# A message-passing kernel: first-pass additions left in PSUM, messages split into two parts for the summing matmuls

### Which function is being tuned?

```python
# layer 0, "first pass" over the edges
msg = relu(x[src] + edge_attr)
agg = segment_sum(msg, dst)
h = x + (x + agg)
f = gelu(bn1(h) @ W1.T + b1) @ W2.T + b2
x = layernorm(x + bn2(h + f))
# layer 1, "second pass" over the edges
m = gelu((x[src] + edge_attr) @ W1m + b1m) @ W2m + b2m
agg = segment_sum(m, dst) / max(degree, 1)
u = gelu(agg @ W1u + b1u) @ W2u + b2u
out = layernorm(x + layer_norm(x + u))
```

### Which lines change?

The addition writes into the PSUM bank and no longer into SBUF. ScalarE applies relu from PSUM into a rounded high part (fp32r), and VectorE makes the low part, relu minus high part, from the same PSUM bank; TensorE sums both parts by fp32r matmuls. The PSUM bank is free for the next edge rows once the low part is made (`lo_made`), no longer once the addition is done. The rows of x lie in eight slots of their own (`m_a`), freed by the addition; before they lay in sixteen, freed by the sum. The parts have four slots. A few places in the tables of the pass's end move by a slot or so.

```diff
-                if n >= ROUND:
-                    pool.wait_ge(pair_summed, n - ROUND + 1)
-                gather(x, lambda g, u: src_p[:, u, g:g + 1], n)
+                if n >= RING_A:                                   # RING_A, PARTS = 8, 4
+                    pool.wait_ge(added, n - RING_A + 1)
+                gather(x, lambda g, u: src_p[:, u, g:g + 1], n, ma_sb, n % RING_A)
...
-            def move_edges(i, s):
+            def move_edges(i, s, left):                           # left is lo_made
                 act.wait_ge(e_in[s % ERING], e_used(i, s))
                 if not (known(i) and ROUND * i + s < 2):
-                    act.wait_ge(added, ROUND * i + s - 1)
+                    act.wait_ge(left, ROUND * i + s - 1)
                 act.copy(e_bank(s)[:], e_all[:, s % ERING, :]).then_inc(e_moved, 1)
 
-            def relu(i, s):
+            def relu_high(i, s):
                 act.wait_ge(added, ROUND * i + s + 1)
-                act.activation(m_sb[s], m_sb[s], ACT.Relu).then_inc(act_made, 1)
+                if not (known(i) and ROUND * i + s < PARTS):
+                    act.wait_ge(pair_summed, ROUND * i + s - PARTS + 1)
+                act.activation(part_hi(s)[:, :, 0:D], e_bank(s)[:].rearrange("p (t d) -> p t d", d=D), ACT.Relu
+                               ).then_inc(act_made, 1)
...
             def sums(i, s):
-                pe.wait_ge(act_made, ROUND * i + s + 1)
+                pe.wait_ge(lo_made, ROUND * i + s + 1)
...
-                for u in (2 * j, 2 * j + 1):
-                    last = tile_sums(bank[q % 2], sel[q % 2], s, u)
+                for t in range(2):
+                    u = 2 * j + t
+                    pe.matmul(bank[q % 2][:, 0:D + 2], sel[q % 2][:, u, :], part_hi(s)[:, t, 0:D + 2],
+                              start=(u == 0), stop=False, skip_group_check=True)
+                    last = pe.matmul(bank[q % 2][:, 0:D], sel[q % 2][:, u, :], part_lo(s)[:, t, 0:D],
+                                     start=False, stop=(u == TILES - 1), skip_group_check=True)
...
-            def add_edges(i, s):
+            def add_edges(i, s, in_place, done):
                 dve.wait_ge(e_moved, ROUND * i + s + 1)
-                dve.wait_ge(m_in[s], m_used(i))
-                dve.tensor_tensor(m_sb[s], e_bank(s)[:].rearrange("p (t d) -> p t d", d=D), m_sb[s], ALU.add
-                                  ).then_inc(added, 1)
+                dve.wait_ge(m_in[s % RING_A], m_used(i, s))
+                e, m = e_bank(s)[:].rearrange("p (t d) -> p t d", d=D), ma_sb[s % RING_A]
+                dve.tensor_tensor(e if in_place else m, e, m, ALU.add).then_inc(done, 1)
+
+            def relu_low(i, s):
+                dve.wait_ge(act_made, ROUND * i + s + 1)
+                dve.scalar_tensor_tensor(out=part_lo(s)[:, :, 0:D], in0=e_bank(s)[:].rearrange("p (t d) -> p t d", d=D),
+                                         scalar=0.0, in1=part_hi(s)[:, :, 0:D].bitcast(F32),
+                                         op0=ALU.max, op1=ALU.subtract).then_inc(lo_made, 1)
...
             def first_pass(i, s):                                 # VectorE
                 if not known(i) or i * ROUND + s < M:
-                    add_edges(i, s)
+                    add_edges(i, s, True, added)
+                earlier = (i, s - 1) if s else (i - 1, ROUND - 1)
+                if not known(i) or 0 <= ROUND * earlier[0] + earlier[1] < M:
+                    relu_low(*earlier)
```

More of the change, by code:

```diff
@@ L20 @@
 PAIRS = TILES // 2
+RING_A, PARTS = 8, 4
 GROUP = TILES * P
@@ L53 @@
 LAST_A = dict(
[L54 to L59, removed]
+    xc=(None, None, -10, -3, -2), h=(None, None, -9, -1, 1), f=(None, None, -9, -1, 1), z1=(None, None, -9, -1, 1),
+    d0=(None, None, -8, NO, NO), d1=(None, None, -7, NO, NO), d2=(None, None, -6, NO, NO),
+    g=(None, None, -7, 0, 2), z2=(None, None, -7, 0, 3), t=(None, None, -5, 1, 4), u=(None, None, -5, 1, 4),
+    uT=(None, None, -5, 1, 5), st=(None, -13, -3, 2, 6), dev0=(None, -12, -3, NO, NO), dev1=(None, -11, -2, NO, NO),
+    x1=(None, -11, -2, 3, 8), x1T=(None, -11, -2, 4, 7), x1Ts=(None, -9, -1, 4, 7), y0=(None, -9, 0, 6, 8),
+    y1=(None, -9, 2, NO, NO), yr=(None, -7, 7, 9, 11), xa=(None, -9, 12, 13, 14), xb=(None, -8, 12, 13, 14),
     degrees=(NO, NO, NO, 15, 16), xab=(None, -6, 12, 13, 14), y=(None, -4, 7, 9, 11))
@@ L199, in build, with part_hi, part_lo @@
                  for s in range(ERING)]
+        with ExitStack() as first:
+            m_a = first.enter_context(nc.sbuf_tensor("m_a", [P, RING_A, 2, D + 4], F32))
+            parts = first.enter_context(nc.sbuf_tensor("parts", [P, PARTS, 2, 2, D + 4], F32R))
         m_all = sb("m_all", [P, ROUND, 2, D + 4])
+        assert RING_A + 2 * PARTS == ROUND
         m_sb = [m_all[:, s, :, 0:D] for s in range(ROUND)]
+        ma_sb = [m_a[:, s, :, 0:D] for s in range(RING_A)]
+        def part_hi(s):
+            return parts[:, s % PARTS, 0, :, :]
+        def part_lo(s):
+            return parts[:, s % PARTS, 1, :, :]
         with ExitStack() as first:
@@ L274, in message_slot @@
         def message_slot(e, i):
-            return m_all[:, 6 * e + i, :, 0:chunks[R + e][1]]
+            return m_all[:, i, :, 0:chunks[R + e][1]]
         def message_rows(e, i, half):
@@ L285, in tiles_a @@
             n0 = chunks[c][0] - R * CHUNK
-            h, xc, f, u = (message_slot(e, i) for i in range(4))
+            h, xc, f, u = (message_slot(e, i) for i in ((0, 1, 2, 3), (6, 5, 7, 8))[e])
             x1, xa, xb = (m_all[:, i, e:e + 1, 0:D] for i in (12, 13, 14))
-            return Tiles_a(xt_x[:, :, n0:n0 + chunks[c][1]], h, xc, f, f, u, x1, xc, message_rows(e, 4, 1), xa, xb)
+            return Tiles_a(xt_x[:, :, n0:n0 + chunks[c][1]], h, xc, f, f, u, x1, xc, m_all[:, (4, 9)[e], 1:2, 0:D], xa, xb)
         def degree_rows(c):
@@ L300, in tiles_b @@
             g2 = m_all[:, 6 * e + 1:6 * e + 3, :, 0:chunks[c][1]]
-            return Tiles_b(message_slot(e, 0), g2, message_rows(e, 3, 0), message_rows(e, 3, 1), message_rows(e, 4, 0),
+            return Tiles_b(message_slot(e, 6 * e), g2, message_rows(e, 3, 0), message_rows(e, 3, 1), message_rows(e, 4, 0),
                            message_rows(e, 4, 1), message_rows(e, 5, 0), some_x[:, n0:n0 + chunks[c][1]])
@@ L338, in build @@
             sem, ("sel_made", "pair_summed", "sum_copied", "sum_turned", "acc_done"))
+        lo_made = sem("lo_made")
         waited = sem("waited")
-        gen_go, gen_added, gen_rel, gen_sel, gen_seg, gen_copied, gen_turned, gen_acc = map(
-            sem, ("gen_go", "gen_added", "gen_rel", "gen_sel", "gen_seg", "gen_copied", "gen_turned", "gen_acc"))
+        gen_go, gen_first, gen_added, gen_rel, gen_sel, gen_seg, gen_copied, gen_turned, gen_acc = map(
+            sem, ("gen_go", "gen_first", "gen_added", "gen_rel", "gen_sel", "gen_seg", "gen_copied", "gen_turned", "gen_acc"))
         (xt_in, a_h, a_xc, a_f, a_z1, a_g, a_z2, a_t, a_u, a_uT, a_rs, a_x1, a_x1T, a_x1Ts, a_xab, a_y, a_yr, a_clear,
@@ L410, in e_used_again, with m_used, m_used_again @@
             return each * (2 * i) + each * (s // ERING + 1) + 16 * (M // ERING)
[L412 to L416, removed]
+        def m_used(i, s):
+            return 32 * (ROUND // RING_A) * i + 32 * (s // RING_A + 1)
+        def m_used_again(i, s):
+            return 32 * i + 32 + (32 * (M // RING_A) if s < RING_A else 0)
         def ez_used(i, q):
@@ L555, in _, with gather @@
         def _(pool):
-            def gather(table, sources, n):
+            def gather(table, sources, n, to, slot):
                 g, j = divmod(n, PAIRS)
@@ L560, in gather @@
                     pool.indirect_dma_start(
-                        out=m_sb[n % ROUND][:, t, :], out_offset=None, in_=table,
+                        out=to[slot][:, t, :], out_offset=None, in_=table,
                         in_offset=bass.IndirectOffsetOnAxis(ap=sources(g, u), axis=0),
-                    ).then_inc(m_in[n % ROUND], 16)
+                    ).then_inc(m_in[slot], 16)
             pool.iota(iota_i[:], pattern=[[1, WIN]], base=0, channel_multiplier=0).then_inc(consts_made, 1)
@@ L574, in _ @@
             for n in range(2 * PAIRS):
-                gather(x, lambda g, u: src_0[:, g, u:u + 1], n)
+                gather(x, lambda g, u: src_0[:, g, u:u + 1], n, ma_sb, n % RING_A)
             pool.wait_ge(lists_made, 2)
             for n in range(2 * PAIRS, M):
-                if n >= ROUND:
-                    pool.wait_ge(pair_summed, n - ROUND + 1)
-                gather(x, lambda g, u: src_p[:, u, g:g + 1], n)
+                if n >= RING_A:
+                    pool.wait_ge(added, n - RING_A + 1)
+                gather(x, lambda g, u: src_p[:, u, g:g + 1], n, ma_sb, n % RING_A)
             def deviation(m, rows, at, n):
@@ L605, in _ @@
                     pool.wait_ge(added, M + n - ROUND + 1)
-                gather(y_dram, lambda g, u: src_u[:, u, g:g + 1], n)
```

(58 more changed lines are left out.)

### What does the profiler show before the change?

The page is one execution under the profiler, slowest core; times in us unless marked ns, Lnnn a source line. Parts: engine busy times, 40 slices in busy tenths (PEclk is TensorE's granted clock), DMA queues, the critical chain, the costliest instruction groups (busy, mean ns, idle before and its releaser), DMA issues.

```text
span 2227.7 us, 37709 instructions
## 1 busy us (share of the span) xinstructions
PE 1914.4 (86%) x9240; PEld 1565.6 (70%) x9240; DVE 1469.5 (66%) x3208; ACT 1312.9 (59%) x2691; POOL 1635.9 (73%) x1690
## 2 busy tenths in 40 slices
PE   4988888888888888888788898999899989989986
PEld 3866766666666676676577777777777778777865
DVE  4665665665655656655556777777777777777763
ACT  5766666665666666666455555655656556555542
POOL 7777777777777777777477777777777777777760
PEclk9999999999999999999989999999999999999987
DMA  8999999999999999999677777777777777777760
GB/s 258 352 313 309 306 300 310 301 301 308 300 294 314 300 304 312 297 309 303 194 206 211 220 229 217 234 218 230 218 226 225 227 216 228 225 214 227 222 186 21
DMA packets 347400, 567.06 MB, mean 255 GB/s; under 512 B 48120, under 2 KB 213620, under 8 KB 347332
## 3 DMA queue, kind: packets, MB, share of 16 engines
q1 hardware_dynamic: 267098, 347.29, 49.0%
q0 software_dynamic: 79872, 218.21, 31.9%
q10 hardware_dynamic: 362, 0.85, 0.1%
HBM read 499.67 MB, written 66.49 MB: 254 GB/s over the span
## 4 chain that ended last, share of the span: by engine, by line
POOL 50%; issue 18%; DMA 14%; PE 10%; DVE 5%; ACT 2%; DVEq 1%; ACTq 0%; POOLq 0%
POOL m_all L560 50%; DMA m_all<-y_scratch,src_u 7%; DMA m_all<-in_x,src_p 7%; PE bank L988 4%; PE bank L1013 2%; DVE bank L1301 1%; DVE m_all L1289 1%; PE bank L1046 1%; ACT m_all L735 1%; PE bank L958 1%; PE bank L885 1%; DMA win_i<-in_dst 1%; DVE m_lo L1306 1%; PE bank L1063 0%; PE bank L970 0%
## 5 line engine op out<-in xcount | busy, mean ns | idle before, releaser
L560 POOL DMA_INDIRECT m_all<-y_scratch,src_u x832 | 811.2, 975 | 259.6 <-issue 231.0
L560 POOL DMA_INDIRECT m_all<-in_x,src_p x816 | 800.6, 981 | 248.6 <-issue 230.3
L1046 PE MATMUL bank<-w1m_sb,e_all 128*128 128x256 f32 x2080 | 557.2, 410 | 88.5 <-DVE m_lo L1306 87.2
L988 PE MATMUL bank<-m_all,sel 128*128 128x257 f32 x1664 | 458.4, 400 | 147.8 <-ACT m_all L735 145.3
L1046 PEld LDWEIGHTS bank<-w1m_sb,e_all 128*128 128x128 f32 x2080 | 398.2, 203 | 161.7 <-DVE m_lo L1306 67.8
L1289 DVE TENSOR_TENSOR m_all<-bank,m_all 128x512 f32<-128x512 f32 x416 | 286.4, 690 | 320.1 <-DMA m_all<-in_x,src_p 291.5
L988 PEld LDWEIGHTS bank<-m_all,sel 128*128 128x128 f32 x1664 | 299.7, 192 | 274.5 <-ACT m_all L735 160.2
L762 ACT ACTIVATE m_hi<-bank 128x512 fp32r<-128x512 f32 x416 | 248.2, 597 | 405.9 <-DVE bank L1301 403.3
L735 ACT ACTIVATE m_all<-m_all 128x512 f32<-128x512 f32 x416 | 261.6, 629 | 362.3 <-DVE m_all L1289 361.6
L1301 DVE TENSOR_TENSOR bank<-bank,m_all 128x512 f32<-128x512 f32 x416 | 290.1, 697 | 242.6 <-DMA m_all<-y_scratch,src_u 214.7
L1013 PE MATMUL bank<-w1m_sb,ez 128*128 128x256 f32 x1248 | 330.4, 388 | 7.8 <-issue 7.8
(11 more groups left out here) (176 smaller groups left out, 1968.7 us busy)
## 6 DMA issues: line engine op xcount, KB each, us to landing
e_all<-in_edge SPq DMA_DIRECT2D x416, 256.0 KB, 5.1
e_all<-in_edgeT SPq DMA_DIRECT2D x208, 256.0 KB, 3.6
ez<-in_edgeT SPq DMA_DIRECT2D x104, 384.0 KB, 4.6
z_scratch<-zc SPq DMA_DIRECT2D x104, 384.0 KB, 6.0
e_all<-z_scratch SPq DMA_DIRECT2D x104, 256.0 KB, 3.5
e_all<-in_edgeT SPq DMA_DIRECT2D x104, 128.0 KB
e_all<-z_scratch SPq DMA_DIRECT2D x104, 128.0 KB
m_all<-y_scratch,src_u POOLq DMA_INDIRECT x832, 3.7
```

What stands on the lines that cost most here:

```text
L560: pool.indirect_dma_start(out=m_sb[n % ROUND][:, t, :], out_offset=None, in_=table, in_offset=bass.IndirectOffsetOnAxis(ap=sources(g, u), ...
L988: return pe.matmul(psum[:, 0:D + 1], selection[:, u, :].bitcast(F32), m_all[:, slot, u % 2, 0:D + 1], start=(u == 0), stop=(u == TILES - 1 ...
L1046: last = pe.matmul(z_bank(s)[:, t * D:(t + 1) * D], eT_sb[s % ERING][:, k, t * P:(t + 1) * P], w1m_sb[:, k, :], start=(k == 0), stop=(k == ...
```

### How long did it take before?

| | |
|---|---|
| time, median of 3 | 2220.12 us |
| the profiled execution | 2229.54 us, span 2227.7 us |
| busy share of the span | PE 86%, DVE 66%, ACT 59%, POOL 73% |
| first gather of the first pass, last one | starts at 5.2 us, starts at 1074.4 us |
| first gather of the second pass, last one | starts at 1102.2 us, starts at 2165.7 us |
| 500 to 700 us: busy | PE 169.45, DVE 118.63, ACT 122.62, POOL 153.10 us |
| 500 to 700 us: granted TensorE clock, DMA share | 0.97, 0.92 |
| mean TensorE clock granted | 0.962 |

### What was predicted before the run?

The prediction took GpSimd's gathers to bound the first pass and summed base, ring, slower slots and matmul saving as 2220 + 8 + 54 - 2 = 2280 us, with 2215 to 2350 us in 8 of 10 cases.

### Faster or slower?

Change in run time: +7.9%.

The changed kernel takes 2395.07 us (median of 8 runs, 2391.14 to 2403.11) against 2220.67 us: 1.0788 times as long, 95% interval 1.0768 to 1.0807, or 174 us more. The profiled execution has a span of 2399.3 us, against 2227.7.

The account below looks back on a forecast made before the run.

Parts of the forecast that it names:

- The pass is bound by gathers, so cheaper matmuls save nothing in its run: First pass: GpSimd's gathers set the pace at 2.57 us per slot of two; TensorE's matmuls wait for messages, so halving them saves nothing.
- The extra 0.68 us nearly fits into VectorE's idle time: First pass, VectorE: the low part costs 159 us in 600 us, against 196 us idle ahead of its additions.
- A loop of about 2.0 us, and 0.5 to 0.9 us of other work that can't overlap, likeliest 2.70 us: First pass, two PSUM banks: addition, low part, copy plus other work take 2.5 to 2.9 us a slot; 2.70 adds 54 us.
- The ring of eight costs about 8 us at the start: First pass's start: with eight slots GpSimd stops about 8 us until the first addition ends, and never recovers them.
- 1 to 2 us saved at the pass's end: End of the first pass: halving TensorE's matmuls saves perhaps 1 to 2 us there.
- The way to the other side: First pass: loop under 2.57 us, gathers about 0.95 instead of 0.985 us, giving 2198 us; faster by over 0.3% had chance 0.13.

### Why the direction was right and the size was not

**The main cause.** The change lets the PSUM bank of a slot go only when VectorE has made the low part, and there are two such banks. So copy, addition, low part of the slot before and next copy run one after another, across two engines that have other work in between. Between the first addition and the last a slot takes 2.935 us, where it took 2.525 before, and 416 slots make up 170 of the 174 us. With the addition put back into SBUF, so that the bank is free at the addition, the kernel took 2273.47 us; with that one wait put back and nothing else changed, 2406.35. The wait alone is worth about 125 us, when each of the two is measured from the runs of the kernel before on its own chip.

**"The pass is bound by gathers, so cheaper matmuls save nothing in its run": right, but half the story.** In the kernel before, GpSimd's idle time in 600 us was 141.9 us, 131.9 of them issue, and TensorE waited for messages, and no experiment became faster than before. What was left out is what less work does to TensorE's clock. It fell from 0.99 to 0.84 in the pass, and node matmuls of the same shape took 517 to 520 ns in place of 367 to 373; VectorE's instructions behind them waited 54 us in 600 (1.5 before), and most of that time the loop stood still. With float32 matmuls of the high part alone the clock was 0.99 again and the time 2356.34 us, 39 us less than the change; this run also lacks the low part's matmuls, so the 39 us are the effect of both together. The lower clock alone is not enough for a loss: without the low part it was 0.85 and the kernel took 2227.99 us, with gathers setting the pace again: VectorE's additions waited 171.6 us of 600 for gathered rows. The Trainium skill, TensorE: Matmul & The Clock Gate, section What's actually happening, says that the throttled clock is the default state and that activity releases it; the trace agrees, with 0.84 where TensorE does less and 0.50 in the stretch behind one in which it was busy for 1.27 us of 3.

**"The extra 0.68 us nearly fits into VectorE's idle time": right.** It took 0.686 us. In the kernel with the bank freed at the addition VectorE was busy for 480.0 of 600 us with all the added work, and gathers set the pace. VectorE's work as such is not the cause, although its sum of busy time (441.5 us in the change against 361.6) would suggest it.

**"A loop of about 2.0 us, and 0.5 to 0.9 us of other work that can't overlap, likeliest 2.70 us": the step that failed.** The bare loop was right, 2.01 us at the pass's start. The rest measured 0.93 us, outside the estimate, and the likeliest value was taken from its middle. The 0.235 us between 2.70 and 2.935, over 416 slots, are 98 of the 115 us by which the forecast of 2280 us missed. Another 19 us lie in the base: the forecast took 2.57 us a slot for the kernel before, whose additions followed one another at 2.525.

What the 0.93 us are can be added up from the starts and ends of the instructions in the change's trace, 300 to 900 us, where a slot takes 2.97 us from copy to copy. The copy, the addition, the low part and the steps between them take 2.02. Other work of VectorE between the end of a copy and the next addition takes 0.45, and the low part waits 0.17 for the relu; together that is 0.62, well inside the estimate. The remaining 0.34 us VectorE stands idle ahead of the addition, 0.22 of it behind instructions that wait for TensorE's node matmuls and 0.06 behind one that waits for ScalarE's node work. These waits are the term that the sum lacked: it counted work that stands between the loop's links, and not what that work itself waits for. With float32 sums of the high part, at a clock of 0.99, the idle time is 0.21 us in place of 0.34 and the other terms stay within 0.02, so that a slot takes 2.86; the lower clock thus accounts for part of the waits at most, and the rest of them is there at full clock too.

**"The ring of eight costs about 8 us at the start": right by itself, wrong as a term of the sum.** Where gathers still set the pace, in the kernel without the low part, 7.5 us was lost in all (2227.99 us). In the change it adds nothing: the first addition starts at 34.1 us with and without it, and no addition waited for gathered rows from 300 to 900 us. A start-up cost on a resource that stops being the bound must not be added to the cost of the new bound.

**"1 to 2 us saved at the pass's end": not there.** From the last addition to the second pass's first gather it is 20.2 us before and 22.2 after.

**The way to the other side, a loop under 2.57 us and gathers at their shortest because additions no longer write SBUF, 2198 us (its terms, 2220 + 8 - 29, give 2199): not borne out.** Gathers did get shorter in the change, 960 ns in the mean against 985, but the loop did not allow any more of them. Without the low part the loop did stay under 2.57 us, with the additions in PSUM; there the gathers took 975 ns, not 0.95 us, and the kernel 2227.99 us.

### What carries over to other kernels?

When an intermediate result moves into a buffer with few copies, write down who frees the buffer before and after, and add up the loop that the new release closes, with all that stands between its links in each engine's program and with what those instructions themselves wait for; the sum of busy time of an engine tells nothing of that. Keep the release at the earliest reader, or give the buffer more copies (which no run here tried), before giving it a later one. And before making an engine that waits anyway cheaper, ask what its clock will do and who waits for its other work.

### What did the runs show of the hardware?

GpSimd's gathers took longer in the kernels whose relu and low part read SBUF. There, with the low part made from SBUF operands alone, the mean gather took 1022 ns, and 1031 with the copy waiting for the low part again; with one operand in PSUM it took 960 ns in the change, at nearly the same pace as the latter. The shortest gather is the same, 940 to 942 ns. In the two kernels that differ least in pace (the change, 403 gathers in 600 us, and the one that makes the parts from SBUF with the same wait, 404), the busy time of the gathers is:

```profile
L575 POOL DMA_INDIRECT m_a<-in_x,src_p x404 | 416.4, 1031 | 185.5 <-DVE parts L1322 100.2 <-issue 85.4
```

against 386.7 us in the change. These two kernels differ in where the addition's result lies, in what the relu and the low part read, and in what frees the slots of x's rows; which of these lengthens the gathers was not tried by itself.
